# A decoder layer in which the memory is read first, spare operand rows are set by memsets, and the first queries travel in halves

**Profiler page.** One profiled execution on the slowest core, in us unless ns is written; L12 is line 12 of the kernel. 1 busy time (PEld: TensorE's weight loads), 2 busy tenths in 40 slices (PEclk: granted clock), 3 DMA queues, 4 the chain that ended last, 5 costly groups with the idle time before them and its releaser, 6 DMA issues.

```text
span 597.1 us, 9530 instructions
## 1 busy us (share of the span) xinstructions
PE 497.0 (83%) x3394; PEld 320.6 (54%) x3394; DVE 363.7 (61%) x874; ACT 334.4 (56%) x659; POOL 157.9 (26%) x277
## 2 busy tenths in 40 slices
PE   7259319999999999999928998989989898989953
PEld 6106103333333333333415997979889797878851
DVE  4898507878887877851236446665646576664343
ACT  4706207787787878788604582736536272637420
POOL 6179102222222222233333322221312222210000
PEclk9758858999999999999978998999989898999985
DMA  6796261003300600001386532424232432410000
GB/s 146 241 277 184 83 144 25 3 2 79 85 1 3 159 3 2 3 2 36 97 276 210 151 115 70 133 70 129 85 106 85 113 115 71 112 45 1 5 5 4
DMA packets 23178, 51.91 MB, mean 87 GB/s; under 512 B 3988, under 2 KB 9308, under 8 KB 22556
## 3 DMA queue, kind: packets, MB, share of 16 engines
q1 hardware_dynamic: 22380, 50.59, 30.3%
q0 software_dynamic: 224, 0.54, 0.3%
q10 hardware_dynamic: 528, 0.18, 0.1%
HBM read 43.67 MB, written 4.72 MB: 81 GB/s over the span
## 4 chain that ended last, share of the span: by engine, by line
PE 65%; DVE 15%; SPq 8%; DMA 5%; issue 3%; ACT 2%; POOL 1%; DVEq 0%; ACTq 0%; POOLq 0%
PE banks L880 45%; PE banks L984 10%; PE banks L1127 6%; SPq L305 4%; DVE banks L706 3%; DVE logits L787 2%; PE banks L995 2%; DMA mring<-in_mask_BxSxS_ik 2%; DVE fa L823 1%; ACT probs L571 1%; DMA operands<-shift_parts 1%; SPq L285 1%; SPq L301 1%; DMA xb_sb<-in_L_xattn_b 1%; SPq L288 1%
## 5 line engine op out<-in xcount | busy, mean ns | idle before, releaser
L571 ACT ACTIVATE probs<-banks 128x512 f32<-128x512 f32 x288 | 159.0, 600 | 63.6 <-PE banks L880 58.0
L706 DVE CUSTOM_DVE_ANT_0 banks<-banks,decay 128x1024 f32<-128x1024 f32 x128 | 155.4, 1243 | 57.4 <-PE banks L880 56.7
L880 PE MATMUL banks<-operands 112*128 112x512 bf16 (+4 forms) x736 | 150.3, 337 | 46.1 <-DMA operands<-shift_parts 21.3
L880 PEld LDWEIGHTS banks<-operands 115*128 115x128 bf16 (+1 forms) x736 | 55.9, 99 | 153.3 <-ACT probs L571 57.8
L880 PEld LDWEIGHTS banks<-mem,pT 128*128 128x128 f32 (+1 forms) x816 | 109.4, 197 | 8.0
L880 PE MATMUL banks<-mem,pT 128*128 128x128 f32 (+1 forms) x816 | 113.0, 282 | 0.0
L787 DVE CUSTOM_DVE_ANT_0 logits<-banks,mring 128x512 f32<-128x512 f32 (+1 forms) x102 | 67.5, 669 | 59.7 <-PE banks L880 26.4
L592 ACT ACTIVATE pT<-banks 128x512 f32<-128x512 f32 (+1 forms) x104 | 60.4, 580 | 52.9 <-PE banks L1127 52.9
L445 POOL TENSOR_SCALAR mring<-mring 128x1024 f32<-128x1024 int32 (+1 forms) x55 | 52.6, 956 | 98.3 <-DMA mring<-in_mask_BxSxS_ik 95.9
L428 POOL TENSOR_SCALAR_AFFINE_SELECT probs<-probs 128x128 f32<-128x128 f32 x128 | 37.5, 293 | 133.5 <-ACT probs L571 133.4
L984 PE MATMUL banks<-probs,v_ext 128*32 128x512 f32 x512 | 68.2, 605 | 0.7 <-ACT probs L571 0.5
(11 more groups left out here) (163 smaller groups left out, 464.4 us busy)
## 6 DMA issues: line engine op xcount, KB each, us to landing
mring<-in_mask_BxSxS_ik SPq DMA_DIRECT2D x47, 512.0 KB, 3.6
operands<-key_parts SPq DMA_DIRECT2D x24, 192.0 KB
operands<-query_parts SPq DMA_DIRECT2D x24, 192.0 KB
operands<-oT SPq DMA_DIRECT2D x8, 320.0 KB
key_parts<-operand_parts SPq DMA_DIRECT2D x10, 256.0 KB, 3.6
query_parts<-operand_parts SPq DMA_DIRECT2D x4, 384.0 KB, 3.9
mring<-in_mask_BxSxS_ik SPq DMA_DIRECT2D x8, 130.0 KB, 2.2
operands<-shift_parts SPq DMA_DIRECT2D x48, 4.0 KB, 1.7
```

The costliest lines, as they stand in the source:

```text
L571: act.activation(probs[:, to, :], PS[:, u % 3, :], ACT.Exp).then_inc(s_p, 1)
L706: dve.tensor_tensor_reduce(out=rows, in0=rows, in1=decay[:, off:off + S], scale=1.0, scalar=-3.0e38, op0=ALU.mult, op1=ALU.max, accum_out= ...
L880: return pe.matmul(o, a, b, start=start, stop=stop, skip_group_check=alone)
```

**Starting point.**

| what | value |
|---|---|
| time, median of 3 runs | 597.83 us (597.56 to 598.66) |
| profiled execution: time, span | 599.18 us, 597.1 us |
| TensorE matmuls busy | 497.0 us (83%) |
| VectorE busy | 363.7 us (61%) |
| ScalarE busy | 334.4 us (56%) |
| GpSimd busy | 157.9 us (26%) |
| TensorE busy in 60 to 75 us, 75 to 90 us, 105 to 120 us | 4.92, 1.97, 14.49 us |
| granted TensorE clock in the same stretches | 0.83, 0.50, 1.00 |
| sync queue in the issue of the memory's last rows, from 28.38 us | 13.05 us |
| first of the nine GpSimd operations on a feed-forward weight; end of the ninth | 33.32 us; 43.03 us |

**Computes.**

```python
def layer(x, ctx, mask):                              # x 1x1024x128, ctx 1x6404x128
    x = x + self_attention(layernorm(x))              # 16 heads of 8; latent keys and values of width 32
    x = x + cross_attention(layernorm(x), ctx, mask)  # one head; logits over 6404 memory rows
    x = x + ffn(layernorm(x))                         # FP4 quantised weights and activations, width 352
    return x

def self_attention(x):
    q, k, v = x @ W_q, x @ W_k, x @ W_v
    latent = (k + v) @ W_down_kv
    k_rec, v_rec = heads(latent @ W_up_k), heads(latent @ W_up_v)
    scores = einsum('bhqd,bhkd->bhqk', heads(q), k_rec) / sqrt(128)
    scores = scores * exp(-0.01 * abs(t_q - t_k))
    return merge(softmax(scores) @ v_rec) @ W_o

def cross_attention(query, mem, mask):
    q = query @ W.T + b
    w = softmax(q @ mem.T + (1 - mask) * -1e6)
    return w @ mem
```

**Modification.** The memory's first read is issued right after the input and the weights, into two tiles that are free then (`mem_front` in room that was padding, `mem_back` over `oT`). Rows 64 to 127 of each operand buffer are set by memsets (VectorE for the queries of the first buffer, GpSimd for the rest) before the parts are loaded, where transfers from constant tiles had filled the zero and one rows; `ONES_PAIR` is a float32 whose two bf16 halves are both 1.0. QL is stored by halves as each is ready, and the first group's QL is loaded by halves, each half counted by its own semaphore. The second read of the memory is issued once the scores of the third group are done, and lies over the first operand buffer instead of the second. The scales of the feed-forward weights move from before the maxima to maxima 28, 36 and 44, and the weights' rounding is cut into 21 steps, one in each of pairs 3 to 23.

```diff
-PART_ROWS = 72
+CLEAR_ROW = 64
+ONES_PAIR = 1.0 + 127.0 * 2.0 ** -16
...
+    MEM_FRONT = 19
+    SCALE_UNITS = (28, 36, 44)
+    QUANT_PAIR = 3
...
+        mem = sb("mem", [P, NK, D])
+        fa = sb("fa", [P, 4, FF]); sb("pad_0", [P, OPB - NK * D - 4 * FF])
         logits_0 = sb("logits_0", [P, S2])
-        pT = sb("pT", [P, 3, BANK]); sb("pad_0", [P, OPB - S2 - 3 * BANK])
-        mem = sb("mem", [P, NK, D])
-        fa = sb("fa", [P, 4, FF]); sb("pad_1", [P, OPB - NK * D - 4 * FF])
+        pT = sb("pT", [P, 3, BANK]); sb("pad_1", [P, OPB - S2 - 3 * BANK])
...
+        def spare_rows(b, w):
+            return ops[b][CLEAR_ROW:P, w, :, :].rearrange("p h n -> p (h n)").bitcast(F32)
...
-                sp.wait_ge(s_lo, NH * (turn_of(w) + 1))
                 for half in range(NH):
+                    sp.wait_ge(s_lo, NH * turn_of(w) + half + 1)
...
+            def load_first_queries(half):
+                sp.wait_ge(s_spare[0], 2)
+                sp.wait_ge(s_qz, 2)
...
+                for s in range(PARTS):
+                    rows = queries(0, QL, half)[s * PARTS * HD:(s + 1) * PARTS * HD, :, :]
+                    sp.dma_start(rows.rearrange("p h n -> p (h n)"),
+                                 q_scratch[0, half, :, :, 0:HG].rearrange("a d h n -> (a d) (h n)")).then_inc(
+                                     s_op0 if half == 0 else s_op[0][0], 16)
...
-            sp.wait_ge(s_const, 1)
-            load_constants(0)
+            sp.dma_start(mem_front[:, :, :], ctx[0, 0:MEM_FRONT * P].rearrange("(t p) d -> p t d", p=P)).then_inc(s_mf, 16)
+            sp.dma_start(mem_back[:, 0:NKF - MEM_FRONT, :],
+                         ctx[0, MEM_FRONT * P:NKF * P].rearrange("(t p) d -> p t d", p=P)).then_inc(s_mb, 16)
+            sp.dma_start(mem_back[0:KREM, NKF - MEM_FRONT, :], ctx[0, NKF * P:S2]).then_inc(s_mb, 16)
             store_parts(KL)
             store_parts(QL)
             load_operand(0, KL)
-            load_operand(0, QL)
-            load_mem()
+            load_first_queries(0)
+            load_first_queries(1)
             store_parts(QU)
             store_parts(KU)
             load_operand(0, QU)
             load_operand(0, KU)
-            sp.wait_ge(s_mt, NC)
-            load_constants(1)
             load_operand(1, KL)
             load_operand(1, QL)
             load_shift(0)
...
+            sp.wait_ge(s_st, (NG - 1) * PU * BLKS // 2)
+            load_mem()
             sp.wait_ge(s_mxd, NG * NH * UNITS)
             sp.dma_start(mask_room(0, MP), mask[0, 0:P, 0:MP]).then_inc(s_mk0, 16)
-            sp.wait_ge(s_st, PAIRS * PU)
-            load_mem()
...
+            pool.memset(spare_rows(0, KL), ONES_PAIR).then_inc(s_spare[0], 1)
+            pool.memset(spare_rows(0, KU), ONES_PAIR).then_inc(s_spare[0], 1)
...
+            for w, value in ((KL, ONES_PAIR), (QL, 0.0), (QU, 0.0), (KU, ONES_PAIR)):
+                pool.memset(spare_rows(1, w), value).then_inc(s_spare[1], 1)
...
+                if 0 <= n - QUANT_PAIR < 21:
+                    quantize_weight((n - QUANT_PAIR) // 7, (n - QUANT_PAIR) % 7)
...
-            dve.memset(one_rows, 1.0)
-            dve.memset(zero_rows, 0.0).then_inc(s_const, 1)
+            dve.memset(spare_rows(0, QL), 0.0).then_inc(s_qz, 1)
+            dve.memset(spare_rows(0, QU), 0.0).then_inc(s_qz, 1)
...
-            for i in range(3):
-                weight_scales(i)
...
             for mu in range(NG * NH * UNITS + 2):
+                if mu in SCALE_UNITS:
+                    weight_scales(SCALE_UNITS.index(mu))
                 max_turn(mu)
...
+                    if hg == 0:
+                        pe.wait_ge(s_op0, 16 * 2 * PARTS)
...
+                if mu == UNITS:
+                    pe.wait_ge(s_op[0][0], 16 * PARTS)
...
                 if c == 0:
-                    pe.wait_ge(s_mem, 32)
+                    pe.wait_ge(s_mf, 16)
+                if c == MEM_FRONT // TPB:
+                    pe.wait_ge(s_mb, 32)
```

More of the change, by code:

```diff
@@ L23 @@
 PARTS = 3
-SLOTS = 5
-PART_ROWS = 72
+SLOTS = 2 * PARTS - 1
+CLEAR_ROW = 64
+ONES_PAIR = 1.0 + 127.0 * 2.0 ** -16
 MATH_ROWS = 112
@@ L109, in decoder_layer @@
             iota_i = sb0("iota_i", [P, S], I32); iota_d = sb0("iota_d", [P, 2 * S - P], I32)
-            sb0("pad_first", [P, NK * P - 4 * S + P])
+            mem_front = sb0("mem_front", [P, MEM_FRONT, D])
+            sb0("pad_first", [P, NK * P - 4 * S + P - MEM_FRONT * D])
             parts_sb = sb0("operand_parts", [P, 4, PARTS, S], BF16)
@@ L178, in decoder_layer, with first_mem @@
         ident_n = qc_hi[:, 1, :]
-        zero_rows, one_rows = oT[0:MATH_ROWS - PART_ROWS, 0, :].bitcast(BF16), oT[0:PARTS, 1, :].bitcast(BF16)
+        mem_back = oT[:, :, :].rearrange("p a (t d) -> p (a t) d", d=D)
+        assert MEM_FRONT + NG * NH * BANK // D == NK
+        def first_mem(k, rows):
+            return mem_front[0:rows, k, :] if k < MEM_FRONT else mem_back[0:rows, k - MEM_FRONT, :]
+        def spare_rows(b, w):
+            return ops[b][CLEAR_ROW:P, w, :, :].rearrange("p h n -> p (h n)").bitcast(F32)
         flat = lambda a: a.rearrange("p a b -> p (a b)")
@@ L186, in decoder_layer @@
         w_lift, w_rec = probs[:, 7, 0:2 * D], probs[:, 7, 2 * D:4 * D]
-        s_x = sem("x_loaded"); s_w = sem("weights_loaded"); s_wk = sem("kv_weights_loaded"); s_mem = sem("mem_loaded"); s_fw = sem("ffn_loaded")
+        s_x = sem("x_loaded"); s_w = sem("weights_loaded"); s_wk = sem("kv_weights_loaded"); s_mem = sem("mem_loaded"); s_mf = sem("first_mem_front_loaded"); s_mb = sem("first_mem_back_loaded"); s_fw = sem("ffn_loaded")
         s_ident = sem("ident_ready"); s_iota = sem("iota_ready"); s_iota2 = sem("iota_clamped")
-        s_tab = sem("tables_ready"); s_one = [sem(f"ones_loaded_{b}") for b in range(NB)]; s_pool = sem("pool_chain"); s_const = sem("constant_rows_ready"); s_idc = sem("identity_copy_ready")
+        s_tab = sem("tables_ready"); s_spare = [sem(f"spare_rows_set_{b}") for b in range(NB)]; s_qz = sem("query_rows_cleared"); s_pool = sem("pool_chain"); s_idc = sem("identity_copy_ready")
         s_var = sem("variance_ready"); s_rstd = sem("rstd_ready"); s_xn = sem("xn_ready")
@@ L198, in decoder_layer @@
         s_op = [[sem(f"lower_operands_loaded_{b}") for b in range(NB)], [sem(f"upper_operands_loaded_{b}") for b in range(NB)]]
-        s_mt = sem("memT_psum_ready"); s_mtc = sem("memT_psum_taken")
+        s_scr0 = sem("first_half_written"); s_op0 = sem("first_half_operands_loaded"); s_mt = sem("memT_psum_ready"); s_mtc = sem("memT_psum_taken")
         s_vclear = sem("v_ext_cleared")
@@ L277, in store_parts @@
                     return
-                sp.wait_ge(s_lo, NH * (turn_of(w) + 1))
                 for half in range(NH):
+                    sp.wait_ge(s_lo, NH * turn_of(w) + half + 1)
                     sp.dma_start(q_scratch[w // 2, half].rearrange("a d h n -> (d h) a n"),
[L281 to L289, removed]
+                                 parts_sb[:, w, :, half * BANK:(half + 1) * BANK]).then_inc(
+                                     s_scr0 if w == QL and half == 0 else s_scr[w], 16)
             def load_operand(g, w):
                 if g == 0:
-                    sp.wait_ge(s_scr[w], 16 * (SLOTS if w in (KL, KU) else NH))
+                    sp.wait_ge(s_scr[w], 16 * (SLOTS if w in (KL, KU) else 1 if w == QL else NH))
+                if g < NB:
+                    sp.wait_ge(s_spare[g], 2 + 2 * g)
+                if g == 0 and w in (QL, QU):
+                    sp.wait_ge(s_qz, 2)
                 for s in range(PARTS):
@@ L300, in load_operand @@
                         src = q_scratch[w // 2, :, :, :, g * HG:(g + 1) * HG].rearrange("f a d h n -> (a d) f (h n)")
-                    sp.dma_start(rows, src).then_inc(s_op[w // 2][g % NB], 16)
+                    sp.dma_start(rows, src).then_inc(s_op0 if g == 0 and w == KL else s_op[w // 2][g % NB], 16)
+            def load_first_queries(half):
+                sp.wait_ge(s_spare[0], 2)
+                sp.wait_ge(s_qz, 2)
+                if half == 0:
+                    sp.wait_ge(s_scr0, 16)
+                else:
+                    sp.wait_ge(s_scr[QL], 16)
+                for s in range(PARTS):
[3 more added lines that the diff above has]
+                                     s_op0 if half == 0 else s_op[0][0], 16)
             def load_mem():
@@ L382, in _ @@
             pool.wait_ge(s_iota, 1)
+            pool.memset(spare_rows(0, KL), ONES_PAIR).then_inc(s_spare[0], 1)
+            pool.memset(spare_rows(0, KU), ONES_PAIR).then_inc(s_spare[0], 1)
+            pool.wait_ge(s_spare[0], 2)
+            pool.wait_ge(s_var, 1)
+            pool.tensor_tensor(rstd[:, :], mv[:, :, 1], half_neg[:, :], ALU.pow).then_inc(s_rstd, 1)
+            pool.wait_ge(s_rstd, 1)
             link(pool.memset(v_ext[:, :, :, :], 0.0))
@@ L385, in _ @@
             pool.wait_ge(s_vclear, 1)
-            pool.wait_ge(s_var, 1)
```

(44 more changed lines are left out.)

**Forecast.** The prediction took the sync queue, not an engine, to bound the kernel's first 88 us. It summed 597.8 - 26 (loop start) - 9 (masks) + 1 (loop) to about 564 us, range 555 to 574 us.

**Effect.** The edit saved 5.7% of the run time.

| | before | after |
|---|---|---|
| time, median of 4 runs | 598.25 us (597.56 to 600.23) | 564.39 us (561.84 to 566.82) |
| profiled execution: time, span | 599.18, 597.1 us | 563.12, 561.0 us |
| first scores of the loop of pairs | 88.03 us | 64.58 us |
| first value product of the loop | 93.66 us | 67.89 us |
| last diagonal value product of the loop | 293.71 us | 267.94 us |

The ratio is 0.9429 with a 95% interval of 0.9376 to 0.9481: the changed kernel is faster by 33.9 us. In the two profiled executions the span is 36.1 us shorter, and the table splits that without a rest. The loop's first scores come 88.03 - 64.58 = 23.45 us earlier. From there to the first value product it is 5.63 us before and 3.31 us after: 2.32 us. From that product to the last diagonal one it is 200.05 us in both. From there to the end it is 303.39 us before and 293.06 us after: 10.33 us.

What follows compares the result with a forecast made beforehand.

Steps and rivals of the forecast that it cites:

- the start of the loop of pairs: Ahead of the loop: freed of constants and memory read in the sync queue, it starts near 62 us instead of 88: 26 us.
- the masks behind the loop: Behind the loop: second memory read moves into it; masks asked for at 294.5 us land near 299 instead of 308.34: 9 us.
- 1 us would be lost inside the loop: Inside the loop: weight scales and 28 us of GpSimd rounding move in where both engines have slack, perhaps 1 us lost.
- The main cause: Sync queue: constants wait for transposes until 64.68 us; first shift loads behind them land at 87.89, though ready since about 61.
- The memory between the stores: Sync queue: the memory read between the operand stores blocks it for 13.05 us; the change puts it in front of everything.
- Maxima near 32 us: VectorE before the loop: without weight scales and with TensorE ready by about 30 us, maxima start near 32, not 36.22.
- the split of the maxima: VectorE, after the 16 maxima and before six shift issues of 3.7 us: the split takes 2 us.
- 53 us for the end of 16 maxima: VectorE before the loop: 16 maxima at about 1.2 us each end near 53 us instead of 58.98 us.
- the memory's transposes at 62 us: Before the loop: the transposes move forward by about 4 to 5 us and end near 62 us.
- The moved weight work: Inside the loop: perhaps 1 us lost; strongest opposing case: it holds up the pairs in full, 28 us, total about 605 us.
- The halves: Before the first maxima: with half of the queries loaded first, TensorE should be ready by about 30 us.

**Why the prediction was right, and where it was off.**

The prediction said 564 us: the sync queue, and not an engine, held the start of the loop of pairs back by 26 us and the masks behind the loop by 9 us, and 1 us would be lost inside the loop. The measured time is 564.39 us, and the cause is the one named. That the total came out so close is in part luck, as the sizes below show.

**The main cause: the first shift no longer stands in the sync queue behind constant rows that wait for the memory's transposes.** The loop's scores need the shift (minus the row maxima, one small row for each part). Its six transfers went out at 58.60 us instead of 79.22 us, and the loop of pairs began at 64.58 us instead of 88.03 us. With the second buffer's constants put back as transfers behind the transposes, everything else left as changed, the kernel took 585.82 us: 21.4 us of the gain of 33.9 us were gone and the loop began at 85.78 us. With only the wait for the transposes put back it took 573.72 us. That wait was a matter of placement: the first copy of the memory lay over the second operand buffer, so nothing could be loaded there until it had been transposed. Moving the memory to other tiles takes the wait away (9.3 us), memsets take the transfers away (another 12.1 us, in that order; the transfers without the wait were not run).

**The memory between the stores** was a smaller, partly hidden hold. With the memory's first read alone put back between the stores of the operands, the kernel took 571.19 us, 6.8 us more. These parts do not add up: with the constants put back and the memory left in front, the loop began only 2.25 us earlier than in the kernel before (85.78 us against 88.03 us), so there the delay by the memory lay to a large part under that by the constants.

**The other end.** The prediction gave 9 us for the second memory read, which blocked the queue for 9.54 us ahead of the masks. The profiles show 10.33 us won behind the loop, and with the second read alone put back ahead of the masks the kernel took 573.51 us, 9.1 us more.

**Maxima near 32 us: this step failed.** The prediction reckoned that VectorE, rid of 4.2 us of weight scales, would begin the maxima near 32 us. They began at 36.64 us, against 36.22 us before. The change had also moved the clear of the value tile on GpSimd (3.52 us), in a line that the cut of the diff leaves out, to where VectorE normalises the input, and one of the eight normalisations took 3.62 us instead of 0.33 us. All that follows, the splits, the stores and the loads of the first queries, came about 4 us later. With the clear moved behind the normalisation the first maximum came at 33.58 us and the kernel took 559.89 us, 4.5 us less (3.1 us between the two profiled spans). Most of the 1.6 us that still lack to 32 us are one VectorE operation, the clamp from which the decay table is made, which GpSimd's memsets then held: it took 2.56 us, against 1.15 us in the kernel before. The Trainium skill, "SBUF — State Buffer", in "SBUF: two separate sides", says that VectorE and GpSimd share one pair of SBUF ports as an exclusive lock, held for a whole instruction, and that transfers do not contend with the engines. Both agree with these traces: one normalisation of 0.33 us lasted 3.62 us beside the 3.52 us clear, and with the clear gone the normalisations took 0.34 us each in the middle of the memory read.

**Other sizes were off too, and some of that met by luck.** The loop's start came 23.45 us earlier and not 26 us, for the reason just given. The maxima began 4.6 us behind the forecast; the split of the maxima, put at 2 us, took 1.0 us. The forecast's 53 us for the end of 16 maxima is not what 16 times 1.2 us from 32 us gives, which is 51 us; VectorE waited in between, and the stretch took 20.93 us, close to the 21 us it had allowed. It had also put the memory's transposes at 62 us, level with the shift: they ended at 64.53 us, and it was for them that TensorE last waited, 0.48 us, at the loop's start. Instead of 1 us lost in the loop, 2.3 us were won: TensorE came into it straight from other work at a granted clock of 1.00, where it had idled for 21.27 us before and the clock was 0.50, so the first 13 products took 3.38 us and not 5.71 us. The moved weight work was free: 198.70 us of the loop hold the same 1446 products in both kernels, with 26.7 us more of GpSimd's time. What the move of the weight scales gains by itself was not run. So the forecast total was right partly by luck: a shortfall of 2.6 us at the start met gains of 3.3 us in the loop and of 1.3 us behind it; the profiled spans differ by 36.1 us, where it had reckoned 34 us.

**The halves** of the first queries stand in the change's name, but VectorE ended its last split at 36.17 us, just ahead of the first maximum at 36.64 us, so little was left for them to win. With the queries loaded whole the kernel took 567.02 us (566.14 to 567.53), and its ratio overlaps that of the changed kernel. Beside a profile with an equally slow clamp the loop began 1.7 us later; what the halves are worth in time stays open.

**What to carry to other kernels.**

In a queue that issues in program order, look not only at what a transfer costs but at what small, urgent transfer stands behind it, and at whether its wait exists only because two tiles share a place. When a stage's hold is removed, its parts need not add up, so undo each alone. And when work is moved to an idle engine, look at what runs beside it in its new place: GpSimd had the time, but not without holding VectorE.

**What the runs showed of the hardware.**

A GpSimd memset did not hold every VectorE operation. While GpSimd set the spare rows of the second buffer, from 20.81 to 28.86 us, VectorE's splits with two inputs took 0.65 us each (two in 1.29 us), as in the kernel before, where no memset ran beside them; the one-input clamp of 1920 columns was held. The timeline of that operation in the kernel before, in the changed kernel, and in the run with the memory between the stores:

```profile
21.81 1.15 DVE L689 TENSOR_SCALAR decay<-iota_d 128x1920 f32<-128x1920 int32 x1
```

```profile
25.79 1.33 DVE L727 TENSOR_SCALAR decay<-iota_d 128x1920 f32<-128x1920 int32 x1
```

```profile
25.99 2.87 DVE L727 TENSOR_SCALAR decay<-iota_d 128x1920 f32<-128x1920 int32 x1
```

It took 1.15 us alone and up to 2.87 us beside memsets that take 1.80 us each; a start 0.2 us later made 1.5 us of difference. GpSimd's side shows the other half: the four memsets took 8.05 us in all where the clamp took 1.33 us, and 7.04 us where it took 2.87 us. The Trainium skill, "SBUF — State Buffer", in "Who interferes with whom", says that a VectorE operation with two SBUF inputs contends only with a GpSimd instruction that reads SBUF, and that between GpSimd and a VectorE operation in a two-port mode the one that issues first blocks the other for its whole instruction. The splits' rows agree with the first; no row says which mode the clamp ran in, but its times and those of the memsets agree with the second. The spread of the changed kernel's runs (561.84 to 566.82 us) is not explained by the clamp alone: where it took 2.65 us, in the run with the second read put back, the loop began 1.05 us later, and the spread is 5.0 us. Each run has one profile, so the rest stays open.

In these runs the backlog of the queue was paid by the smallest transfer behind it. The last of the shift's six transfers of 4 KB landed 6.88 us after its issue when 1.3 MB of constants and the next operands had gone out ahead of them (5.49 us in the kernel before, with the same ahead), and 5.16 us with the operands alone. In the changed kernel, where the first shift goes out behind nothing, the median of all 48 shift transfers from issue to landing is 1.8 us.
